# A fused state-space and gated-MLP kernel: its prelude rearranged

### What is the reference?

```python
x = x + ssm(x, lengths, log_dt, C, log_A_real, A_imag, D)        # x: (128, 32, 512)
x = x + mlp(x, W_gate, W_up, W_down, A_*, B_*, adapters)         # F = 1376, 16 adapters of rank 16

# ssm: H = 32 channels, N = 64 modes, L = 512
dt = exp(log_dt); A = -exp(log_A_real) + 1j * A_imag; dtA = A * dt[:, None]
Cs = (C[..., 0] + 1j * C[..., 1]) * (exp(dtA) - 1) / A            # the coefficients
K = 2 * einsum('hn,hnl->hl', Cs, exp(dtA[:, :, None] * arange(L))).real   # the sums
y = causal_convolution(x * mask, K) + x * mask * D                # then masked again

# mlp, with a low-rank term (adapter of the batch row) added to each of the three products
gate = x @ W_gate.T + lora; up = x @ W_up.T + lora
down = (silu(gate) * up) @ W_down.T + lora
```

### Which lines change?

It does the following.

- The last six steps of the coefficients go from GpSimd to VectorE, and the factor 2 is taken into the terms at the start (`act.mul` by -0.5 and 0.5 on ScalarE), so two steps of GpSimd fall away. Two clears of block 0's tiles (128x1024 and 128x640) leave the middle of that chain; smaller ones come behind it.
- `EARLY` is 3: block 2 is turned before the sums, behind 8 transposes of the identity, and its load is issued ahead of the first x tile. ScalarE moves it in the new step M.
- Block 3 is turned before the jobs B 0 and B 1. Block 4 is turned at its old place, but its moves (N), V 2 and P 2 come behind the Toeplitz casts T 0 and T 1.
- 16 transposes of the identity stand before the first convolution (F).
- The remaining blocks stand one place further up, so that the splits S come behind the last block.
- The loads of the blocks 5 and 6 go behind the first Toeplitz rows' load and ahead of those of rows 2 and 3.

```diff
@@ constants
-EARLY = 2
+EARLY = 3
+FILL_W, FILL_C = 8, 16
-SUMMED, ANGLES_E, PACKED_C = 3, 8, 22
+SUMMED, ANGLES_E, SCALED, NUMERATORS = 2, 7, 8, 14
+PACKED_C = 16
@@ Shared.gpsimd, Shared.scalar
-        re_im = prm[:, 3:0:-2, :]
-        pool.wait_ge(sem("rates_exp"), 2)
-        pool.tensor_scalar(prm[:, 3, :], prm[:, 2, :], -1.0, None, ALU.mult).then_inc(sem("pool_step"), 1)
+        re_im = prm[:, 3::22, :]
+        pool.wait_ge(sem("halves"), 2)
+        pool.tensor_tensor(prm[:, 11:13, :], re_im, re_im, ALU.mult).then_inc(sem("pool_step"), 1)
...
+        act.mul(self.prm[:, 3, :], self.prm[:, 2, :], -0.5).then_inc(sem("halves"), 1)
+        act.mul(self.prm[:, 25, :], self.prm[:, 1, :], 0.5).then_inc(sem("halves"), 1)
@@ the plan
-            self.plan = [("O", 0), ("P", 0), ("K",)] + blocks(0, 2) + [w[0], ("V", 0), ("V", 1)] + blocks(2, 2) + \
-                [("O", 1), ("U", 0), ("U", 1)] + blocks(4, 2) + [("P", 1)] + blocks(6, 2) + \
-                [("O", 2), ("A", 0), ("A", 1), w[1], ("P", 2), ("V", 2), ("F",), ("T", 0), ("T", 1)] + \
+            self.plan = [("O", 0), ("M",), ("P", 0), ("K",), w[0]] + blocks(0, 2) + [("V", 0), ("V", 1)] + \
+                blocks(2, 2) + [("O", 1), ("U", 0), ("U", 1)] + blocks(4, 2) + [("P", 1)] + blocks(6, 2) + \
+                [("O", 2), ("A", 0), ("A", 1), w[1], ("F",), ("T", 0), ("T", 1), ("N", w[1][1]), ("V", 2), ("P", 2)] + \
                 conv(0) + blocks(8, 1) + [("U", 2), w[2], ("V", 3)] + blocks(9, 1) + [("T", 2)] + \
...
-                [w[7], ("S", 1), ("S", 0)] + blocks(17, 1) + [w[8], ("R",)]
+                blocks(16, 1) + [w[7], ("S", 1), ("S", 0)] + blocks(17, 1) + [("R",)]
@@ sizes
-        self.PADDED = 3
-        self.CLEARED = 4 if stacked else 0
+        self.PADDED = 1 if stacked else 3
+        self.CLEARED = 5 if stacked else 0
-        self.solo = 3 if stacked else FC
+        self.solo = 4 if stacked else FC
@@ sync
-        sp.dma_start(self.resid[:, :, :], self.x[:, 0:ht, :]).then_inc(sem("x_first"), 16)
         sp.wait_ge(sem("zeroed"), 1)
         sp.dma_start(self.kernel_dram.ap()[:, 0:PAD], self.zeros[:, :]).then_inc(sem("stored"), 16)
-        for fc in range(2, EARLY + 2):
+        load_turn(2, P)
+        sp.dma_start(self.resid[:, :, :], self.x[:, 0:ht, :]).then_inc(sem("x_first"), 16)
+        for fc in range(3, EARLY + 2):
             load_turn(fc, P)
...
-        load_turn(EARLY + 2, P)
         sp.wait_ge(sem("stored"), 16 * self.KERNEL_DMAS)
         for j in range(self.nx):
             load_toep(0, j, j)
-        for fc in range(EARLY + 3, FC):
+        for fc in range(EARLY + 2, FC):
             load_turn(fc, P)
@@ gpsimd
-            pool.memset(self.wd_all[:, 1:FC, L + WROWS + 2 * RANK:], 0.0).then_inc(sem("cleared"), 1)
+            tail = L + WROWS + 2 * RANK
+            pool.memset(self.wd_all[:, :, tail:], 0.0).then_inc(sem("cleared"), 1)
+            pool.wait_ge(sem("cleared"), 1)
+            pool.memset(self.wd_all[SHORT:P, 0, 0:tail], 0.0).then_inc(sem("cleared"), 1)
+            pool.wait_ge(sem("cleared"), 2)
@@ coefficients
-        pool.memset(self.wg_all[:, 0, :], 0.0).then_inc(sem("padded"), 1)
-        pool.memset(self.wd_all[:, 0, :], 0.0).then_inc(sem("padded"), 1)
+        if not self.stacked:
+            pool.memset(self.wg_all[:, 0, :], 0.0).then_inc(sem("padded"), 1)
+            pool.memset(self.wd_all[:, 0, :], 0.0).then_inc(sem("padded"), 1)
...
-        step(pool.tensor_scalar(pair(scaled), pair(scaled), 2.0, None, ALU.mult))
...
-        step(pool.tensor_tensor(pair(by_a), pair(n), pair(scaled), ALU.mult))
-        step(pool.tensor_tensor(pair(by_a_turned), turned_pair(n), pair(scaled), ALU.mult))
-        re, im, to_im, to_re = (pack[:, k // 2, k % 2 * N:(k % 2 + 1) * N] for k in (4, 5, 6, 7))
-        step(pool.tensor_tensor(re, prm[:, by_a, :], prm[:, by_a + 1, :], ALU.add))
-        step(pool.tensor_tensor(im, prm[:, by_a_turned, :], prm[:, by_a_turned + 1, :], ALU.subtract))
-        step(pool.tensor_tensor(to_im, prm[:, by_a_turned, :], prm[:, by_a_turned + 1, :], ALU.subtract))
-        step(pool.tensor_scalar(to_re, re, -1.0, None, ALU.mult))
@@ vector: the same six steps, ahead of the product with the second sines
+        dve.wait_ge(sem("pool_step"), NUMERATORS)
+        step(dve.tensor_tensor(pair(by_a), pair(n), pair(scaled), ALU.mult))
+        step(dve.tensor_tensor(pair(by_a_turned), prm[:, n + 1:n - 1:-1, :], pair(scaled), ALU.mult))
+        step(dve.tensor_tensor(re, prm[:, by_a, :], prm[:, by_a + 1, :], ALU.add))
+        step(dve.tensor_tensor(im, prm[:, by_a_turned, :], prm[:, by_a_turned + 1, :], ALU.subtract))
+        step(dve.tensor_tensor(to_im, prm[:, by_a_turned, :], prm[:, by_a_turned + 1, :], ALU.subtract))
+        step(dve.tensor_scalar(to_re, re, -1.0, None, ALU.mult))
         dve.wait_ge(sem("act_step"), SINES_B)
         step(dve.tensor_tensor(trig[:, 2:4, :], trig[:, 2:4, :], mags[:, 1:3, :], ALU.mult))
@@ tensor
-        pe.wait_ge(sem("pool_step"), PACKED_C)
+        pe.wait_ge(sem("dve_step"), PACKED_C)
...
         last.then_inc(sem("pack_turned"), 1)
+        if self.stacked:
+            for _ in range(FILL_W):
+                pe.transpose(self.shared.banks[1][:, 0:P], ident[:, :], ident[:, :])
         for fc in range(2, EARLY):
             turn(fc, P)
...
             elif step[0] == "F":
                 pe.wait_ge(sem("ab_lo"), self.AB)
                 for k in range(2):
                     pe.wait_ge(sem(f"b_moved{k}"), SHARED_B // 2)
+                for _ in range(FILL_C):
+                    pe.transpose(self.td_ps[0][:, 0:P], ident[:, :], ident[:, :])
```

More of the change, by code:

```diff
@@ L186, in gpsimd @@
         prm = self.prm
-        re_im = prm[:, 3:0:-2, :]
-        pool.wait_ge(sem("rates_exp"), 2)
-        pool.tensor_scalar(prm[:, 3, :], prm[:, 2, :], -1.0, None, ALU.mult).then_inc(sem("pool_step"), 1)
+        re_im = prm[:, 3::22, :]
+        pool.wait_ge(sem("halves"), 2)
+        pool.tensor_tensor(prm[:, 11:13, :], re_im, re_im, ALU.mult).then_inc(sem("pool_step"), 1)
         pool.wait_ge(sem("pool_step"), 1)
-        pool.tensor_tensor(prm[:, 11:13, :], re_im, re_im, ALU.mult).then_inc(sem("pool_step"), 1)
-        pool.wait_ge(sem("pool_step"), 2)
         pool.tensor_tensor(prm[:, 13, :], prm[:, 11, :], prm[:, 12, :], ALU.add).then_inc(sem("pool_step"), 1)
@@ L199, in scalar @@
         act.activation(self.prm[:, 2, :], self.prm[:, 0, :], ACT.Exp).then_inc(sem("rates_exp"), 1)
+        act.wait_ge(sem("rates_exp"), 2)
+        act.mul(self.prm[:, 3, :], self.prm[:, 2, :], -0.5).then_inc(sem("halves"), 1)
+        act.mul(self.prm[:, 25, :], self.prm[:, 1, :], 0.5).then_inc(sem("halves"), 1)
     def vector(self, dve):
@@ L421, in __init__ @@
                 conv(2) + blocks(12, 1) + [("X", 1), w[4]] + blocks(13, 1) + \
-                conv(3) + blocks(14, 1) + [("X", 2), w[5]] + blocks(15, 1) + [("X", 3), w[6]] + blocks(16, 1) + \
-                [w[7], ("S", 1), ("S", 0)] + blocks(17, 1) + [w[8], ("R",)]
+                conv(3) + blocks(14, 1) + [("X", 2), w[5]] + blocks(15, 1) + [("X", 3), w[6]] + \
+                blocks(16, 1) + [w[7], ("S", 1), ("S", 0)] + blocks(17, 1) + [("R",)]
         else:
-            self.plan = [("K",)] + weights + [("G",), ("R",), ("V", 0)] + \
+            self.plan = [("M",), ("K",)] + weights + [("G",), ("R",), ("V", 0)] + \
                 [(s, j) for j in range(ht) for s in "UTCD"] + turned
@@ L782, in turned_pair @@
             return prm[:, k + 1:k - 1:-1, :]
-        z, by_c, by_c_turned, n, by_a, by_a_turned, scaled = 11, 14, 16, 18, 20, 22, 24
+        z, by_c, by_c_turned, n, by_a, by_a_turned, scaled = self.coefficient_slots()
         mag1, inv, whole, near = 8, 13, 4, 5
-        re_im = prm[:, 3:0:-2, :]
+        re_im = prm[:, 3::22, :]
         c_pair = self.shared.c_raw[:, :, :].rearrange("h n c -> h c n")
@@ L798, in coefficients @@
         pool.memset(self.g_fac[:, :, NA:], 0.0).then_inc(sem("padded"), 1)
-        pool.memset(self.wg_all[:, 0, :], 0.0).then_inc(sem("padded"), 1)
-        pool.memset(self.wd_all[:, 0, :], 0.0).then_inc(sem("padded"), 1)
+        if not self.stacked:
+            pool.memset(self.wg_all[:, 0, :], 0.0).then_inc(sem("padded"), 1)
+            pool.memset(self.wd_all[:, 0, :], 0.0).then_inc(sem("padded"), 1)
         pool.wait_ge(sem("dve_step"), INVERSE)
         step(pool.tensor_tensor(pair(scaled), re_im, prm[:, inv, :].unsqueeze(1).to_broadcast([H, 2, N]), ALU.mult))
-        step(pool.tensor_scalar(pair(scaled), pair(scaled), 2.0, None, ALU.mult))
+        assert done[0] == SCALED
         pool.wait_ge(sem("params_in"), 32)
@@ L811, in coefficients, with coefficient_slots @@
         step(pool.tensor_tensor(prm[:, n + 1, :], prm[:, by_c_turned, :], prm[:, by_c_turned + 1, :], ALU.subtract))
-        step(pool.tensor_tensor(pair(by_a), pair(n), pair(scaled), ALU.mult))
```

(35 more changed lines are left out.)

### What did one profiled run look like?

One profiled execution on the slowest core, in us unless ns is written; L12 is line 12 of the kernel. 1 busy time (PEld: TensorE's weight loads), 2 busy tenths in 40 slices (PEclk: granted clock), 3 DMA queues, 4 the chain that ended last, 5 costly groups with the idle time before them and its releaser, 6 DMA issues.

```text
span 1037.7 us, 14210 instructions
## 1 busy us (share of the span) xinstructions
PE 1010.6 (97%) x4613; PEld 831.2 (80%) x4613; DVE 660.9 (64%) x1169; ACT 408.8 (39%) x597; POOL 67.2 (6%) x103
## 2 busy tenths in 40 slices
PE   5799999999999999999999999999999999999997
PEld 4787888788887888878887888878888788878886
DVE  6774695747946497556957479464975559664333
ACT  4565333643235422453336432354224532353321
POOL 8211000000000000000000000001000000000000
PEclk9999999999999999999999999999999999999999
DMA  8452100131001310032100310013100220000001
GB/s 218 112 162 77 22 20 1 42 82 35 4 0 58 74 30 0 0 76 65 20 0 35 87 32 7 0 55 76 30 0 0 73 68 20 0 27 14 1 1 43
DMA packets 85618, 43.33 MB, mean 42 GB/s; under 512 B 69180, under 2 KB 76152, under 8 KB 83672
## 3 DMA queue, kind: packets, MB, share of 16 engines
q1 hardware_dynamic: 85592, 43.01, 15.9%
HBM read 34.50 MB, written 8.47 MB: 41 GB/s over the span
## 4 chain that ended last, share of the span: by engine, by line
PE 83%; DVE 7%; ACT 5%; issue 2%; POOL 2%; DMA 1%; ACTq 0%; DVEq 0%; POOLq 0%
PE ring L1614 16%; PE ring L1612 16%; PE ring L1613 16%; PE ring L1684 7%; PE down L1613 7%; PE down L1614 7%; PE down L1612 7%; PE td L1614 2%; PE td L1613 2%; PE td L1612 2%; ACT low_hi L984 1%; ACT low_hi L976 1%; DVE xT L1292 1%; DVE low_f L1337 1%; ACT low_lo L977 1%
## 5 line engine op out<-in xcount | busy, mean ns | idle before, releaser
L1612 PE MATMUL ring<-xT_hi,wgs_hi 128*128 128x512 f32 x704 | 275.7, 392 | 0.7 <-DVE silu L1420 0.7
L1614 PE MATMUL ring<-xT_hi,wgs_lo 128*128 128x512 f32 x704 | 276.3, 393 | 0.0
L1613 PE MATMUL ring<-xT_lo,wgs_hi 128*128 128x512 f32 x704 | 275.1, 391 | 0.0
L1001 ACT CAST act_hi<-silu 128x512 fp32r<-128x512 f32 (+1 forms) x88 | 54.5, 620 | 324.9 <-DVE silu L1420 324.8
L1420 DVE TENSOR_TENSOR silu<-silu,ring 128x512 f32<-128x512 f32 (+1 forms) x88 | 60.2, 684 | 181.4 <-PE ring L1684 180.4
L1612 PEld LDWEIGHTS ring<-xT_hi,wgs_hi 128*128 128x128 f32 x704 | 132.3, 188 | 29.5 <-DVE silu L1420 1.3
L1613 PEld LDWEIGHTS ring<-xT_lo,wgs_hi 128*128 128x128 f32 x704 | 132.2, 188 | 28.3
L1614 PEld LDWEIGHTS ring<-xT_hi,wgs_lo 128*128 128x128 f32 x704 | 132.2, 188 | 27.8
L1292 DVE STREAM_TRANSPOSE xT<-x_mid 32x128 f32<-32x128 f32 x448 | 135.6, 303 | 6.7
L1613 PE MATMUL down<-wds_lo,act_hi 128*128 128x512 f32 (+1 forms) x352 | 137.4, 390 | 0.0
L1614 PE MATMUL down<-wds_hi,act_lo 128*128 128x512 f32 (+1 forms) x352 | 137.4, 390 | 0.0
(11 more groups left out here) (207 smaller groups left out, 1188.1 us busy)
## 6 DMA issues: line engine op xcount, KB each, us to landing
tl<-kernel_rows SPq DMA_DIRECT2D x32, 256.0 KB, 3.3
x_quads<-in_x SPq DMA_DIRECT2D x448, 16.0 KB, 1.7
x_mid<-in_x SPq DMA_DIRECT2D x7, 1024.0 KB, 7.0
out_x<-resid SPq DMA_DIRECT2D x7, 1024.0 KB, 4.0
stage<-in_L_cond_W_gate SPq DMA_DIRECT2D x10, 256.0 KB, 4.5
stage<-in_L_cond_W_up SPq DMA_DIRECT2D x10, 256.0 KB, 4.7
stage<-in_L_cond_W_down SPq DMA_DIRECT2D x10, 256.0 KB, 5.0
resid<-in_x SPq DMA_DIRECT2D x1, 1024.0 KB, 7.9
```

What stands on the lines that cost most here:

```text
L1001: act.copy(self.act_hi[0:rows, fc % 2, :], self.silu[0:rows, :]).then_inc(sem("act_hi"), 1)
L1612: pe.matmul(out, lh, rh, start=start, stop=False)
L1613: pe.matmul(out, lh, rl, start=False, stop=False)
L1614: return pe.matmul(out, ll, rh, start=False, stop=stop)
```

### What were the times without the change?

| | |
|---|---|
| median of 3 runs | 1041.47 us (1041.14 to 1041.58) |
| the profiled execution: time | 1039.4 us |
| its span | 1037.7 us |
| TensorE busy | 1010.6 us, 97% |
| VectorE, ScalarE, GpSimd busy | 660.9, 408.8, 67.2 us |
| TensorE busy in 0 to 17 / 17 to 23 / 23 to 28 us | 10.45 / 0.83 / 3.83 us |
| in 28 to 40 / 40 to 54 / 54 to 68 us | 7.43 / 13.52 / 12.74 us |
| granted TensorE clock in 40 to 54 us | 0.88 (1.00 in the other stretches up to 170 us) |
| TensorE busy in 95 to 170 us | 74.84 us |

### What did the forecast say?

From about 81 us TensorE runs without a gap, so only the prelude can gain, microsecond for microsecond. Terms 2.2 + 1.2 + 1.3 + 1.8 = 6.5 us, some 0.3 perhaps lost, gave 1035.3 us, between 1032.5 and 1038.8.

### Did it help?

Change in run time: -0.6%.

| | before | after |
|---|---|---|
| median | 1041.53 us of 4 runs (1041.14 to 1042.28) | 1035.17 us of 4 runs (1034.46 to 1036.56) |
| ratio of the two | | 0.994, 95% interval 0.9923 to 0.9957 |
| span of the profiled execution | 1037.7 us | 1034.8 us |
| idle time of TensorE before the first convolution / its start / its end | 3.03 / 40.35 / 43.72 us | none / 39.64 / 41.59 us |
| first low-rank product | 67.81 us | 64.03 us |

The kernel became 6.4 us faster in the median. The two profiled executions differ by 2.9 us only: the prelude is 3.55 us shorter, the rest 0.65 us longer. That of before, at 1039.4 us, was 2.1 us quicker than its median, that of after, at 1036.56 us, 1.4 us slower than its own. In all eight traces of this document the rest takes 956.2 to 957.5 us, so what was won was won in the prelude.

The account below looks back on a forecast made before the run.

Parts of the forecast that it names:

- first two terms: Prelude up to the first convolution: sums about 2.2 us earlier, Toeplitz casts perhaps 1.2 us more.
- The sums about 2.2 us earlier, and with them the first convolution: Prelude: shorter GpSimd coefficient chain starts the sums about 2.2 us earlier; Toeplitz rows follow, also 2.2 us earlier.
- The casts perhaps 1.2 us earlier: Toeplitz casts no longer behind block 4's copies, third order step and 0.67 us mask product: perhaps 1.2 us more.
- 1.3 us from the fillers, which keep the rate: Before the first convolution: identity fillers bridge 3.03 us idle and keep the rate, 2.1 us instead of 3.37: 1.3 us.
- allowed 0.3 us for this: Before the first convolution: of the 6.5 us some 0.3 may be lost where fillers hold it back.
- 1.8 us from one block less at the end: Prelude's end: one weight block less before the low-rank products, so they start about 1.8 us sooner.
- The way to the other side: Block 2's load lands late, holding back the sums by 4 us; fillers, late splits eat the rest: 1044 us; slower 0.03.

### Why was the prediction right in its sum, and not in its parts?

**The main cause.** The prelude, the work before the loop over tiles, got shorter at three places, and each was worth about 2 us. With the coefficients' part of the change alone (fewer steps on GpSimd, the last six on VectorE) the kernel took 0.9985 of before, 1.6 us less. With the casts of the Toeplitz rows alone put back behind block 4's moves it took 1037.61 us, by its ratio 2.5 us more than the new kernel. With the later weight blocks alone put back one place it took 1037.98 us, by its ratio 2.2 us more. Together that is 6.3 us, against 6.4 measured. The agreement is partly luck. The fillers (transposes of the identity that keep TensorE busy) and the early place of block 3 lost 2.8 and 2.4 us by the medians, so if these could simply be added up, some 5 us of gain would have no run behind them. Each of the sizes is good to about 2 us. Block 2's turning ahead of the sums, which was never taken out alone, and a higher clock are what is left to explain them.

**The sum against the traces.** The prediction added 2.2 + 1.2 + 1.3 + 1.8 = 6.5 us. In the two traces the low-rank products start 3.78 us earlier: the first convolution starts 0.71 us earlier where 2.2 + 1.2 were forecast, takes 1.42 us less where 1.3 were forecast, and from its end to the low-rank products 1.65 us less pass where 1.8 were forecast. The medians reach 6.4 us because the traced execution of before was 2.1 us quicker than its median and that of after 1.4 us slower than its own. So the sum came out right while its first two terms together gave a fifth of their size in the traces.

**The sums about 2.2 us earlier, and with them the first convolution.** The first half was right, the second failed. The factors were ready at 21.08 us against 23.34, but TensorE started the sums at 21.57 (1.82 us earlier), as block 2's transposes ended then. What was not forecast: the 16 products took 2.0 us instead of 3.5. Before, TensorE had been nearly idle since 17.4 us and ran them every 0.22 us, now it was busy and ran them every 0.12. So the sums ended 3.3 us earlier and the kernel rows left at 25.07 us instead of 27.88. The prediction took this lead on to the convolution by way of the Toeplitz rows. They did not set its start, before or after: their loads were issued at 33.26 and 29.89 us and landed within 3.8 and 4.5 us, and ScalarE took the first of them at 37.75 and 36.79 us only, behind other work. The path runs through TensorE's and VectorE's list of jobs instead, and there the lead was lost: with the wait for block 3 and its transposes in between, the first B job started at 27.33 us instead of 27.66, and block 4 was turned at 35.94 us, where before turned its block of that place at 35.78. In before's own order, where nothing waits for block 3, the same lead did arrive: 1.6 us with the coefficients alone changed.

**The casts perhaps 1.2 us earlier.** Right in mechanism, and the term was sized too small. The cast that the convolution waits for came 2.05 us earlier (37.48 us against 39.53), though TensorE's work ahead of it had gained nothing. Putting the old order back cost 1.97 us at the convolution, some 0.8 us of it a lower rate in that execution, and by the times about 2.5 us of the whole. In the trace of before, VectorE's copies of the block, the order step and the mask product together took from 37.62 to 39.53 us, 1.9 us.

**1.3 us from the fillers, which keep the rate.** This step failed. The first convolution did take 1.95 us instead of 3.37, with its first product in 0.47 us instead of 0.76. But without any filler it did so too (first product 0.47 us, start 37.15 us instead of 39.64), and the kernel took 1033.03 us, by its ratio 2.8 us less. In that run TensorE idled 1.25 us before the convolution and kept the full clock; the 3.03 us of before had been shortened by the other parts of the change. The 16 transposes took 1.7 us in the new kernel, and 2.5 to 2.8 us where they ran at half rate. Without fillers the convolution started 0.84 us after its cast; by that it could have started at 38.3 us in the new kernel, an estimate, and the fillers held it 1.3 us. The prediction allowed 0.3 us for this. No run takes away the fillers and the early place of block 3 together, so how far the two losses overlap is open.

**1.8 us from one block less at the end.** Right: 2.4 us between the traces with only the blocks' places changed, some 2.2 us of time. The wait for the last load did not vanish, it grew from 0.21 us to 1.29, but it now lies before products that start 3.78 us earlier.

**The way to the other side.** I had feared that block 2's load comes late. It came in time. Block 3 was the one waited for: TensorE stood 1.42 us ahead of the B jobs until its first piece had landed. Its load was no later than in the kernel before, 9.0 us from issue to landing against 8.8, both issued at 15.98 us; the new order turns it at 24.98 us instead of 35.78. With two B jobs ahead of it the kernel took 1033.52 us, and the casts came 2.5 us earlier. This loss was in no term.

**What the terms left out.** Before's own median holds about 2 us that its quick executions don't have, and the clock tells them apart: in 46 executions of it those at a mean clock of 0.996 and more took 1039.92 us, those at 0.992 and less 1041.98. The four of after lie between 0.994 and 0.998. So part of the 6.4 us may be that the new prelude runs less often at the low clock. From 16 to 23 us TensorE is busy 6.62 us instead of 1.64 (5.61 without fillers, so block 2's transposes do most of it). That this busy stretch is what keeps the clock up afterwards is argued from the windows, not shown by a run of its own; and the new kernel still has 0.50 from 27 us to about 36. How often the new kernel falls to it, four executions can't tell. The Trainium skill, page "TensorE: Matmul & The Clock Gate", section "The HAM clock gate (the "warmup" mystery)", says that TensorE's default is the throttled state of 1.2 GHz, which activity releases; the traces agree, with sums at 0.22 us each after idle time and 0.12 after work. The same part of the page, in the Trainium skill, warns of clock records that can't be trusted on trn2, and here too: in the first trace of before the record says 1.00 from 16 to 40 us, while its sums ran as slowly (2.07 us for eight) as under a recorded 0.50 (2.08 us).

### What carries over to other kernels?

- Fillers that keep TensorE's rate must end before the data they bridge to are there. Measure the kernel without them after the rest of the change is in: the idle time they were meant for may be gone, and on an engine that runs in order they then delay the work itself (1.3 us by the traces and 2.8 us by the medians, for 24 transposes).
- Moving work from the end of a prelude into an early hole pays only as far as its loads keep up; put into the hole what has landed, and let work without a load go first.
- An early step gives its time to a later one only as long as the path between them runs through it. Look for the chain to the later step in the trace before adding the terms up, and again after the change.
- A forecast whose sum comes true can still have a wrong term. Undo the parts one at a time before the next kernel copies all of them.

### What did the runs show of the hardware that I had not expected?

- The kernel before took 1039.07 to 1045.53 us in 46 executions on two chips. Between two traced executions 5.7 of 6.1 us lie in the prelude. The mean clock was 0.990 to 0.992 in 30 of the 46, 0.985 in the slowest and 0.996 to 0.998 in 13 quick ones (0.986 and 0.994 in the other two), with the low stretches between 20 and 50 us in the trace of the slowest.
- The granted clock in the records can read 1.00 where products run at half rate: eight sums of the kernel before took 2.07 us under a recorded 1.00, 2.08 us under 0.50 in another execution, and 1.09 us in the new kernel. The spacing of equal products is the surer sign.
- The clock rose again while TensorE did nothing but transposes: with weight block 3 turned behind the first two B jobs it stood at 0.50 from 32 to 38 us and at 0.97 from 38 to 39, and from 24.85 us on to the first convolution at 38.76 TensorE had run transposes only. The convolution's first product then took 0.48 us, the full rate. The Trainium skill, page "TensorE: Matmul & The Clock Gate", section "PE-mode transpose", says that the full clock doesn't engage for transpose mode; for these float32 transposes against the identity the trace disagrees.
- In that same kernel the clock fell after 1.05 us of idle time, and in the new kernel without fillers the first convolution kept its rate after 1.25 us. So the length of the last gap alone does not tell whether the rate is kept.
